# Graph layer on one core: a landing count for every second group of GpSimd's gathers

**Trace summary.** One profiled execution on the slowest core, in us unless ns is written; L12 is line 12 of the kernel. 1 busy time (PEld: TensorE's weight loads), 2 busy tenths in 40 slices (PEclk: granted clock), 3 DMA queues, 4 the chain that ended last, 5 costly groups with the idle time before them and its releaser, 6 DMA issues. The chain is left out here.

```text
span 2593.8 us, 46158 instructions
## 1 busy us (share of the span) xinstructions
PE 1862.9 (72%) x8913; PEld 1259.6 (49%) x8914; DVE 1392.4 (54%) x4619; ACT 459.9 (18%) x1013; POOL 1050.7 (41%) x1214
## 2 busy tenths in 40 slices
PE   1696458777777758875785887687688778699950
PEld 0353434443544445544454664554564545477740
DVE  5799737667246615661662465265256346255563
ACT  0353310110111111111111121111121111123210
POOL 1255446633523435633243454233164413247710
PEclk7798768766866778777677777776796866789885
DMA  4222133321521343324134233313332412424433
GB/s 131 72 78 63 55 108 88 88 63 54 164 63 47 95 124 85 105 83 127 40 90 143 69 89 101 107 48 106 95 93 66 150 47 66 138 81 127 121 107 108
DMA packets 162113, 238.99 MB, mean 92 GB/s; under 512 B 22879, under 2 KB 130681, under 8 KB 161945
## 3 DMA queue, kind: packets, MB, share of 16 engines
q0 software_dynamic: 46336, 126.03, 17.2%
q10 hardware_dynamic: 82416, 78.99, 9.9%
q1 hardware_dynamic: 33193, 31.96, 3.9%
HBM read 210.89 MB, written 26.01 MB: 91 GB/s over the span
## 5 line engine op out<-in xcount | busy, mean ns | idle before, releaser
L611 POOL DMA_INDIRECT ring<-rows_d,stage x960 | 929.8, 968 | 1229.3 <-PE bank L967 969.7
L942 PE MATMUL bank<-region_k 128*125 x830 | 393.4, 569 | 164.3 <-DVE region_k L1354 133.4
L967 PE MATMUL bank<-ring,region_v 128*125 x1120 | 456.3, 521 | 48.1 <-DVE region_v L1327 23.3
L1354 DVE TENSOR_SCALAR region_k<-iota,win_start,region_k 128x500 f16 x830 | 354.1, 427 | 1.8 <-issue 1.2
L1352 DVE TENSOR_SCALAR region_k<-iota,region_k 128x125 f16 x830 | 224.1, 270 | 214.6 <-issue 159.2
L942 PEld LDWEIGHTS bank<-region_k 128*125 x830 | 136.8, 165 | 371.5 <-issue 332.0
L1327 DVE SCALAR_TENSOR_TENSOR region_v<-iota,tile_start,dstT 128x500 f16 x280 | 206.5, 740 | 187.9 <-issue 180.0
L993 PE MATMUL bank<-region_k 125*125 125x512 f16 x400 | 146.4, 527 | 221.8 <-DMA region_k<-rows_d 221.8
L967 PEld LDWEIGHTS bank<-ring,region_v 128*125 x1120 | 196.7, 176 | 209.7 <-issue 167.7
L1406 DVE TENSOR_SCALAR col_deg<-bank 125x1 f32<-125x1 f32 x50 | 7.9, 158 | 468.8 <-PE bank L1049 468.8
L922 PE MATMUL bank<-region_v 128*125 128x256 f32 x848 | 225.4, 425 | 25.0 <-issue 24.9
(11 more groups left out here) (286 smaller groups left out, 2001.2 us busy)
## 6 DMA issues: line engine op xcount, KB each, us to landing
region_k<-rows_d ACTq DMA_DIRECT2D x48, 875.0 KB
ring<-rows_d,stage POOLq DMA_INDIRECT x960, 2.8
region_k<-rows_d ACTq DMA_DIRECT2D x8, 1000.0 KB
region_v<-xT_d ACTq DMA_DIRECT2D x53, 125.0 KB, 4.8
xT_d<-region_r ACTq DMA_DIRECT2D x51, 125.0 KB, 2.2
region_v<-in_x_dram SPq DMA_DIRECT2D x5, 1250.0 KB
rows_d<-region_r SPq DMA_DIRECT2D x50, 125.0 KB
region_k<-in_x_dram ACTq DMA_DIRECT2D x50, 125.0 KB
```

Source lines behind the costliest of these rows:

```text
L611: pool.indirect_dma_start(out=ring[:, c, :], out_offset=None, in_=rows_d, in_offset=bass.IndirectOffsetOnAxis(ap=stage[:, c:c + 1], axis=0 ...
L942: m = pe.matmul(out, lo_hot[:, bass.ds(slot + u, 1), :], key_hot[:, bass.ds(slot + u, 1), :], start=False, stop=False, skip_group_check=True)
L967: m = pe.matmul(total, hot_slots[:, bass.ds(hot + s, 1), :], ring[:, bass.ds(slot + s, 1), :], start=False, stop=False, skip_group_check=True)
L1354: last = dve.tensor_scalar(key_hot[:, bass.ds(slot + u, 1), :].rearrange("p a t -> p (a t)"), iota[:, 0:KEYS], win_flat[:, bass.ds(w, 1)], ...
```

**Timings so far.**

| what | before |
|---|---|
| median of 3 runs | 2593.69 us (2593.48 to 2595.01) |
| profiled execution: its own time | 2595.59 us |
| profiled execution: span | 2593.8 us |
| granted TensorE clock, mean | 0.759 |
| TensorE / DVE / GpSimd busy | 72% / 54% / 41% |
| GpSimd's gathers (L611) | 960, busy 929.8 us, idle before them 1229.3 us |
| of that idle time, for a slot (TensorE L967) | 969.7 us, 108 times |
| TensorE's visits (L967): idle before them | 48.1 us |

**Reference program.**

```python
xn = _layernorm(x, axis=-1)
h_sparse = _maxk(xn @ W_neigh, 32)          # 32 largest of each row
msg = h_sparse[src]                         # one row for each edge
summed = segment_sum(msg, dst, n)
deg = segment_sum(ones, dst, n)
neigh = summed / maximum(deg, 1)
x = x + xn @ W_self + neigh + mix(xn)       # mix: linear attention with a gate
x = x + ffn(_layernorm(x))                  # rows chosen by a learned weight
```

**Change tried.** SyncE's second count and the hold before the copy of the index words go. Instead, GpSimd waits before every odd group of the ring until all groups before it have been counted in `s_landed`, which now begins at 1; TensorE's wait is moved by the same 1.

```diff
-        s_restage = sem("s_restage")
...
             sp.wait_ge(s_bounds, 1)
-            sp.sem_inc(s_restage, RING)
+            sp.sem_inc(s_landed, 1)
...
                         sp.sem_inc(s_landed, 1)
-                        sp.sem_inc(s_restage, 1)
...
                         hold(pool, s_slot_free, g + 1)
+                        if q % 2:
+                            hold(pool, s_landed, g + 1)
                         if first:
                             hold(pool, s_stage, half + 1)
...
-                            hold(pool, s_restage, g + 6)
                             pool.tensor_copy(stage[:, nx:nx + AHEAD], srcT[:, bass.ds(at, AHEAD)]).then_inc(s_stage, 1)
...
-                pe.wait_ge(s_landed, g + 1)
+                pe.wait_ge(s_landed, g + 2)
```

**After the run.** Run time went up by 1.5%.

The changed kernel takes 2629.44 us (median of 7 runs, 2627.64 to 2638.84) against 2593.44 us (8 runs, 2589.50 to 2596.45): the medians lie 36.0 us or 1.4% apart, and the ratio, estimated from all the runs, is 1.0149, 95% interval 1.0135 to 1.0162, which is about 39 us. The changed kernel is slower. The profiled execution took 2629.34 us, with a span of 2627.6 us and a mean granted clock of 0.751.

What follows compares the result with a forecast made beforehand. Prediction: GpSimd's gathers set the end in the last ten positions; 17 stalls of about 1.95 us (33 us), less 3 us for copies and 1 us of slack, add about 29 us: 2623 us, range 2608 to 2642; slower 0.92.

Steps and rivals of the forecast that it cites:

- Where the end is set: Last ten positions: TensorE finishes together with GpSimd's gathers, which set the end, with about 1 us of slack.
- the ring's lead: Groups GpSimd has gathered ahead in the eight-group ring; TensorE was said to eat them up in the last ten positions.
- the 1 us of slack: At the end, between gathers and TensorE: about 1 us that the added stalls spend before they show, leaving about 29 us.
- the earlier waits cost nothing: Before the last ten positions GpSimd waits 969.7 us for slots, so a slower gather there should cost nothing.
- the heavy tiles of the first turn: First turn: a caution that its heavy tiles might add a little time; no size given.
- What the removed count returns: SyncE's dropped increment and the removed hold before the copy: said to cost nothing visible and return nothing.
- The size of a stop: GpSimd at each pair of groups: 1.55 us plus 0.3 to 0.5 us, about 1.95 us; 17 make 33 us.
- What the copies return: GpSimd's eight copies in the last positions, 0.36 us each, now lie inside stalls: 3 us taken off.
- the prediction's sum for the stretch: From 2294.64 us to the last visit: 33 us of stalls, less copies and slack, about 29 us.
- Its other sum: Same 17 stalls if the 2.8 us landing counts from the gather's end: near 2.9 us each, 45 us in all.
- The strongest way to the other side: At the odd groups: landing counted so soon that GpSimd hardly stalls, time stays 2594 us; within 0.2% given 0.05.

**Why the prediction was right, and what it mis-sized.**

**The cause of the 36 us.** In the last ten positions the gathers of GpSimd set the pace, and the new wait makes them slower: at every second group GpSimd stops until the group that it has just issued has landed. Seventeen such stops, 46.5 us of idle time in the trace, follow its last long idle time; sixteen of them delay the last visit, and the stretch from GpSimd's restart to that visit takes 222.2 us instead of 180.5 us. With the wait in the last 40 of 240 groups alone the kernel took 2634.5 us, and with it in the first 200 groups alone 2591.6 us, against 2593.35 us of the kernel before.

**Where the end is set: right, but not by the rows it was read from.** The prediction said that GpSimd runs without a pause from 2294.64 us on, and that TensorE eats up the ring's lead and finishes with the gathers. It took this from the starts of the last gather and of the last degree matmul, 2474.7 and 2475.1 us. But no visit reads the last group: before, the last visit starts at 2473.98 us, ahead of that group's fourth gather, and after the change, released by the same count, it starts ahead of the first (TensorE and GpSimd in after):

```profile
2505.34 0.68 PE L966 MATMUL bank<-ring,region_v 128*125 x1 [4.38 <-SPq L512]
2505.63 0.97 POOL L611 DMA_INDIRECT ring<-rows_d,stage  x1 [3.36 <-SPq L512]
```

Other rows show it: the starts of DVE's copy of the degree sums out of TensorE's bank, one for each position, behind its last visit. In the kernel before, those of the forty-third, the forty-sixth and the fiftieth:

```profile
2338.22 0.16 DVE L1406 TENSOR_SCALAR col_deg<-bank 125x1 f32<-125x1 f32 x1 [4.35 <-PE bank L1049]
...
2393.12 0.16 DVE L1406 TENSOR_SCALAR col_deg<-bank 125x1 f32<-125x1 f32 x1 [4.41 <-PE bank L1049]
...
2475.39 0.16 DVE L1406 TENSOR_SCALAR col_deg<-bank 125x1 f32<-125x1 f32 x1 [5.25 <-PE bank L1049]
```

The forty-fourth to forty-sixth position took 18.2 to 18.4 us each, TensorE's own pace, and the last four 20.0 to 21.7 us, the pace of the gathers (20.82 us for four groups); after the change the last seven took 23.8 to 27.5 us. So the lead was spent even before the change. Whether the 1 us of slack that the prediction took off was there, the traces don't settle; it is not in the difference, since the last visit starts 4.34 us before and 4.22 us after the change behind the last gather that it needs.

**That the earlier waits cost nothing: right.** There GpSimd waits for slots anyway. With the wait in the first 200 groups alone it stood 324.8 us for the count, its wait for slots fell from 969.7 to 666.7 us, and the time did not change beyond its interval. The caution that the heavy tiles of the first turn might add a little was not needed.

**What the removed count returns: right.** With the second count gone but one more group allowed in flight the kernel took 2593.44 us: dropping it gives nothing that the medians show, and the added wait costs nothing where what it waits for has already landed. This run also rules out the added instructions as the cause.

**The size of a stop: too small.** The prediction took 2.8 us of landing from the gather's start, less the 1.25 us after which the next one starts anyway, plus 0.3 to 0.5 us for SyncE's count and the wake-up, an estimate that no row of before bears out: 1.95 us, and 33 us for 17 stops. The landing was right, and does count from the gather's start (2.79 us from 2333.47 us). But from landing to the next gather's start it took 0.92 us, 0.15 us by way of SyncE and 0.77 us on GpSimd itself, where 0.30 us lie between two gathers back to back. A stop stands 2.74 us in the trace, 2.44 us more than those 0.30 us. Before the change 175.0 us passed from GpSimd's restart to the last gather that a visit waits for, after it 215.9 us (to 2501.12 us): 40.9 us, 2.56 us for each of sixteen stops, with the copies that lie inside half of them. The other 0.8 us of the stretch's 41.7 us came up behind that gather: the last visit ran at a granted clock of 0.50, 0.67 us a matmul instead of 0.41 us.

**What the copies return: too much.** The prediction took off 0.36 us for each of eight copies, 3 us. That is the time from a copy's start to the next gather's, but 0.30 us of it lie between two gathers in any case. In the kernel before, with the copy of 2325.16 us between them:

```profile
2324.20 0.95 POOL L611 DMA_INDIRECT ring<-rows_d,stage  x1 [0.30 <-issue]
2325.52 0.97 POOL L611 DMA_INDIRECT ring<-rows_d,stage  x1 [0.16 <-POOL stage L619]
```

1.32 us from start to start instead of 1.25 us: the eight copies cost 0.6 us, and no more could come back.

So the prediction's sum for the stretch, 33 - 3 - 1 = 29 us, is 12.7 us short of the 41.7 us that the traces show: 7.9 us for the stops, 3 us for the copies, 1 us for the slack and 0.8 us for the last visit. The mechanism held, the sizes did not, and the forecast time looks better than its terms because the medians differ by only 36.0 us. Its other sum, 45 us with the landing counted from the gather's end, came nearer, but for a reason that the trace doesn't bear out.

**The strongest way to the other side** was a counted landing that comes so soon that GpSimd hardly stops. It is what the kernel with one more group in flight does, and 2593.44 us is what it takes; with the group just issued it didn't happen: no gather of the changed kernel landed in under 2.6 us.

The Trainium skill, "DMA: Bandwidth & Descriptors", section "Anatomy of one DMA — SWDGE (gpsimd) path", states a fixed cost of about 2.0 us for a DMA, most of it the wait for confirmation that the last byte has landed. The traces agree in so far as a gather's instruction is 0.95 us and its landing comes 2.8 us after its start, so that a wait for it costs far more than the next issue; how much of the 2.8 us is confirmation no run shows. The page's fit, 2.0 us plus bytes over 436e3, would give an estimate of 2.3 us for the 128 rows of 1 KB of one gather; the measured 2.8 us decides.

**What stays open.** The wait in the last 40 groups alone cost 41.2 us, as much as the stretch grew, the whole change 36.0 us. The intervals (1.0146 to 1.0181 and 1.0135 to 1.0162) overlap and the two were not timed side by side, so no cause is shown for those 5 us. One candidate is that the early waits give a little back. From the end of the first position's visits to that of the fortieth's, the two kernels with a wait at every odd group there took 1846.1 and 1843.7 us, the three without, or nearly without, early stops 1850.6, 1849.4 and 1850.8 us. But that is one execution each, and with the wait in the first 200 groups alone the median is only 1.75 us lower, which is within its interval.

**What to carry to other kernels.**

A wait for "everything so far" before the next issue puts a landing time on the issuing engine; a wait for all but the newest group cost nothing here, where a group takes longer to issue (5 us) than its last gather takes to land and be counted (3.7 us to the restart). Look for the stretch in which the producer has no idle time left: a slower producer cost there in full (41.2 us with the wait in that part alone), and nothing clear of the noise where it waits for free slots anyway. For the price of a wait on a DMA take the landing and then measure the way from landing to restart, which the prediction had guessed at half its length; here that way, through another engine's count, was 0.9 us.

**What the runs showed that was not expected.**

The count begins only when SyncE comes to it. After the change GpSimd's first group of gathers started at 285.75 us, and the second stood until the count began (timeline of GpSimd in after):

```profile
285.75 2.10 POOL L611 DMA_INDIRECT ring<-rows_d,stage  x1 [1.28 <-issue]
...
325.78 0.94 POOL L611 DMA_INDIRECT ring<-rows_d,stage  x1 [33.87 <-SPq L512]
```

33.9 us lost at the start, and no harm: TensorE's first visit came at 363.7 us, against 367.8 us before. With the wait before every group the first gather started 39 us later than with the whole change; the first visit was 2.3 us later, and TensorE stood 12.3 us for the count within the first position.

TensorE's granted clock fell where it began to stand for gathers. The last positions of before and after (window, length, busy us of the engines, PEclk, DMA share, GB/s):

```profile
2338.00:2476.00 138.00, 128.54 (x834) 104.93 (x833) 77.88 (x256) 41.03 (x92) 106.37 (x114) 0.95 0.45 122
```

```profile
2329.00:2508.00 179.00, 139.19 (x827) 111.51 (x827) 77.25 (x253) 40.47 (x92) 109.97 (x118) 0.84 0.35 98
```

0.84 of full speed on the mean instead of 0.95. From 2377.7 to 2382.3 us, after TensorE had stood 3.5 us for a group, it was 0.79, between the two levels of 1.2 and 2.4 GHz, and 16 matmuls of line 921 took 4.65 us, which at 1.00 before (there line 922) took 3.69 us. Where the gathers set the pace this is hidden, but for the last visit, behind which no gather is waited for.
